# A spectral layer and a Sobel layer on Trainium2: the gradient's matmuls all in two 64-row halves, and the strips put aside in pairs

## The chip, the cores and the metric

The kernel runs on one core of one Trainium2 chip. The metric is the device time of one execution in microseconds; the number given for a kernel is the median of its runs. TensorE, VectorE, ScalarE, GpSimd and SyncE are PE, DVE, ACT, POOL and SP in the profile. Each has its own instruction stream, and they meet only through semaphores.

## What is computed

```python
x = x + spectral(group_norm(x), W)          # x: (8, 512, 512, 32) float32
x = x + gradient(group_norm(x))

def group_norm(v):                          # 16 groups of 2 channels
    mean and variance of each image's group over H, W and its two channels

def spectral(v, W):                         # W: (32, 32, 32, 32)
    low = rfft2(v, axes=(1, 2))[:, :32, :32, :]
    mixed = einsum('bxyc,xycd->bxyd', low, W)
    return irfft2(zero-padded mixed, s=(512, 512))

def gradient(v):
    p = average over the 3x3 neighbours that exist
    gx, gy = p convolved with the two 3x3 Sobel kernels (zero padding)
    return sqrt(gx * gx + gy * gy + 1e-6)
```

## The kernel before

There are three passes. The forward pass (`forward_pass`, from line 205) reads all of x once, sums what the norm needs and forms the low modes. The modes pass mixes the 32 x 32 modes with W and writes the result, split into a high and a low float32r part, to a tensor `mixed_modes` in HBM. The gradient pass (`gradient_pass`, from line 648) reads x a second time, adds the inverse transform `y`, forms the gradient's magnitude, adds it and stores the output. The change lies in the gradient pass alone.

**Tiling of the gradient pass.** A turn is one image and one half of the channels (16 of 32); there are 16 turns (`TURNS`). A turn has 9 tiles (`TILES`), a tile is two blocks of 32 image rows (28 of them valid), and a tile has 8 steps, one for each group of two channels. That makes 72 steps a turn and 1152 in all. The last 8 image rows of every image (the strips) are done at the end for all images together, in 16 more steps that have no inverse transform of their own. The 128 partitions of a tile are 4 phases of the image column (column modulo 4) by 32 rows.

**What one step does on each engine.** Steps are pipelined by lags (`LAG_...`): in the iteration of step s each engine works for several steps.
- PE: `y(s)`, eight matmuls of 64 rows by 32 columns into the two banks of `yps` (the trace shows 16 records for them); then `gradient(s-2)`, twelve matmuls: four of 64 rows by 128 columns (`sides(0)`), four of 128 rows (`taps` with all partitions), four of 64 rows (`sides(1)`), all 512 elements wide, into the two banks of `gps[s % 2]`. The data is `phi` (x rounded to float32r) and `plo` (the rest). The two halves of `sides` use different rows of the array and write different banks; the direction that each writes is swapped in `sides(1)`, which first waits for the semaphore `sides_done`.
- DVE: adds `yps` to x in `xb` (`add_y`, line 1121), forms `plo` (line 1129), adds the two squares (line 1138), adds mean and magnitude to x (`result`, line 1148).
- ACT: copies x to `phi` (line 1052), squares `gps` (line 1060), takes the root (line 1070).

`yps` is one buffer, so `y(s+1)` waits for `add_y(s)`. `gps`, `phi`, `plo`, `sq`, `ssum` and `mag` are double. In tile 0 the two blocks have different weights, and each 512-element matmul of the gradient is two of 256.

**Beside the steps.** Twice a tile (steps 1 and 5 of tiles 0 to 7) PE forms one channel of the next turn's `g_t` (`spread`, `make_g`, lines 898 and 899): four matmuls with all 128 rows, the high modes in rows 0 to 63 and the low ones in rows 64 to 127, after which ACT copies the result out of `mps` (`keep_g`, line 1025). POOL fetches the modes for it two channels ahead (`fetch`, line 859). In step 6 of each tile PE forms the columns beyond the image's edge of the next tile (`ghost_columns`, line 943) into `mps`, as soon as that tile's x is there (`x_in`), and ACT copies them into `xb` (line 1043). In the last tile of a turn, in each of its 8 steps, PE forms the strip's part of y (`put_aside`, line 918 into `mps`), ACT copies it to one of two buffers `aside` (line 1034), which it may do only when the DMAs out of that buffer two steps ago have landed (`strip_out`), and POOL issues four DMAs to `strip_y` in HBM (line 869).

**Order and queues.** The order on each engine is written out by hand in `emit` of each engine: PE has y, gradient, spread, put_aside, ghost_columns. SP's queue carries x in and out: when a tile's last `result` is done it issues the store of the tile (line 806), waits until it has landed and issues the eight loads of the tile after next but one into the same of the three slots (line 775). Turns 1 to 14 run in a hardware loop of seven rounds with two turns in each. `alone` marks a place in an engine's stream with a semaphore of its own and costs no wait.

## Time and profile before

| | us |
|---|---|
| median of 3 runs | 5017.93 |
| lowest and highest | 5013.53, 5020.41 |
| profiled execution | 5023.63 |
| its span, first to last instruction | 5022.1 |
| mean granted TensorE clock | 0.957 |

How to read it. The page of the profile gives busy time and share of the span for each engine, the span in 40 slices, the chain of work that ended last, and the costliest groups of instructions. The timeline lists instructions in order of time; neighbours with the same form are merged into one row, whose first number is the start of the first of them, the second the time until the last of them ends, and the count behind x. A matmul's end is modelled, so the distance between starts says more than a duration. In a form, 64\*128 is rows by columns of the array and 64x512 is the data. PEld is the weight load. Line numbers are those of the kernel before.

### The profile page before, as it was taken

To read this page: it belongs to the slowest core of one execution; us is meant where nothing else is said; L and a number is where in the kernel's file an instruction comes from. 1 tells how busy PE (TensorE), PEld (TensorE's weight loads), DVE (VectorE), ACT (ScalarE), POOL (GpSimd) and SP (SyncE) were. 2 spreads that over 40 slices of the span, in tenths; PEclk is the share of its full clock that TensorE was granted. 3 is DMA by queue.
4 is the path that set the end of the run, shared out by engine and by line. 5 is a ranking of instruction groups with operands and counts; after the bars stand their busy time and mean duration, and the time that the engine had idled before them with its cause. 6 is when DMAs were issued, how large, how long until landed. Compare 5 with 4: busy or idle time off the path is not lost.

```text
span 5022.1 us, 121780 instructions
## 1 busy us (share of the span) xinstructions
PE 4618.5 (92%) x41682; PEld 2361.8 (47%) x41682; DVE 3823.7 (76%) x5959; ACT 3101.6 (62%) x4554; POOL 458.9 (9%) x799
## 2 busy tenths in 40 slices
PE   6999993499999999999999999999999999999995
PEld 2333333355454545454545454545454545454542
DVE  5999985477878777868786878677868787877774
ACT  1222224377777677767776777677767776777664
POOL 2000000001010101010101010101010101010000
PEclk8999996699999999999999999999999999999997
DMA  9999980456666566656666667566656666666664
GB/s 303 381 383 383 392 334 12 128 133 156 155 152 163 136 161 148 159 138 157 152 157 141 157 146 162 134 162 145 156 139 156 155 155 146 157 147 161 158 141 95
DMA packets 199293, 891.09 MB, mean 177 GB/s; under 512 B 51505, under 2 KB 56050, under 8 KB 126994
## 3 DMA queue, kind: packets, MB, share of 16 engines
q1 hardware_dynamic: 173010, 858.87, 64.2%
q0 software_dynamic: 25664, 24.38, 2.3%
q8 instruction: 338, 5.54, 0.5%
q14 instruction: 281, 2.30, 0.2%
HBM read 601.98 MB, written 281.09 MB: 176 GB/s over the span
## 4 chain that ended last, share of the span: by engine, by line
PE 71%; DMA 4%; issue 3%; ACT 1%; DVE 1%; POOL 0%; SPq 0%; POOLq 0%; ACTq 0%; DVEq 0%
PE gps L971 54%; PE yps L918 13%; DMA strip_y<-aside 4%; PE mps L898 2%; PE mps L899 1%; PE mps L918 1%; PE mps L943 1%; DMA g_t<-strip_y 0%; DVE plo L1129 0%; ACT sq L1060 0%; ACT aside L1034 0%; ACT phi L1052 0%; POOL strip_y L869 0%; DVE xb L1121 0%; DMA first_modes<-mixed_modes 0%
## 5 line engine op out<-in xcount | busy, mean ns | idle before, releaser
L971 PE MATMUL gps<-phi,hmat 64*128 64x512 f32 (+3 forms) x7776 | 2059.2, 454 | 22.1 <-DVE plo L1129 11.1
L971 PE MATMUL gps<-plo,hmat 64*128 64x512 f32 (+3 forms) x7776 | 1694.8, 375 | 0.0
L971 PEld LDWEIGHTS gps<-phi,hmat 64*128 64x128 f32 (+1 forms) x7776 | 857.9, 188 | 1331.3 <-issue 1296.9
L1121 DVE TENSOR_TENSOR xb<-xb,yps 128x520 f32<-128x520 f32 x1152 | 803.9, 698 | 730.1 <-PE yps L918 703.5
L1060 ACT ACTIVATE sq<-gps 128x1024 f32<-128x1024 f32 x1168 | 1185.2, 1015 | 0.3 <-PE gps L971 0.3
L1052 ACT ACTIVATE phi<-xb 128x520 fp32r<-128x520 f32 x1168 | 758.8, 650 | 455.8 <-PE gps L971 432.8
L971 PEld LDWEIGHTS gps<-plo,hmat 64*128 64x128 f32 (+1 forms) x7776 | 955.2, 191 | 97.5
L1070 ACT ACTIVATE mag<-ssum,eps_t,gscale 128x512 f32<-128x512 f32 x1152 | 932.8, 810 | 22.7 <-DVE xb L1148 22.7
L1129 DVE TENSOR_TENSOR plo<-xb,phi 128x520 fp32r<-128x520 f32 x1168 | 811.5, 695 | 135.4 <-ACT phi L1052 135.4
L1138 DVE TENSOR_TENSOR ssum<-sq 128x512 f32<-128x512 f32 x1168 | 803.1, 688 | 105.1 <-ACT sq L1060 71.9
L1148 DVE SCALAR_TENSOR_TENSOR xb<-xb,mean,mag 128x516 f32<-128x516 f32 x1152 | 864.5, 750 | 0.0
L918 PE MATMUL yps<-g_t,eh_t 64*32 64x260 f32 x18432 | 816.6, 395 | 33.9 <-issue 19.2
L340 DVE BATCH_NORM_STATS2 bn<-xa 128x6 f32<-128x512 f32 x1024 | 615.7, 678 | 91.7 <-DMA xa<-x_dram 88.6
L274 PE MATMUL zps<-xa,fh_t 128*64 128x512 f32 x2048 | 473.7, 606 | 83.9 <-DMA xa<-x_dram 81.5
L859 POOL DMA_DIRECT2D stage<-mixed_modes x242 | 175.5, 725 | 2888.0 <-PE mps L899 2773.0
L314 ACT ACTIVATE zs<-zps 128x512 f32<-128x512 f32 x128 | 76.5, 598 | 516.3 <-PE zps L274 516.3
L1025 ACT ACTIVATE g_t<-mps 128x520 f32<-128x520 f32 x244 | 156.9, 643 | 379.1 <-PE mps L899 379.1
L918 PEld LDWEIGHTS yps<-g_t,eh_t 64*32 64x32 f32 x18432 | 234.2, 105 | 313.9 <-issue 252.9
L274 PEld LDWEIGHTS zps<-xa,fh_t 128*64 128x64 f32 x2048 | 175.1, 139 | 368.5 <-issue 365.1
L869 POOL DMA_DIRECT2D strip_y<-aside x512 | 257.5, 504 | 634.5 <-ACT aside L1034 579.0
L1034 ACT ACTIVATE aside<-mps 128x260 f32<-128x260 f32 x128 | 49.3, 385 | 228.6 <-DMA strip_y<-aside 135.3
L898 PE MATMUL mps<-ew_lo,stage 128*128 128x260 f32 x480 | 151.1, 336 | 0.0
(104 smaller groups left out, 1380.7 us busy)
## 6 DMA issues: line engine op xcount, KB each, us to landing
xb<-x_dram SPq DMA_DIRECT2D x1152, 256.0 KB, 5.9
xa<-x_dram SPq DMA_DIRECT2D x128, 2048.0 KB, 14.2
out_dram<-xb SPq DMA_DIRECT2D x576, 448.0 KB
stage<-mixed_modes POOLq DMA_DIRECT2D x242, 64.0 KB, 5.8
mixed_modes<-split SPq DMA_DIRECT2D x8, 1024.0 KB
strip_y<-aside POOLq DMA_DIRECT2D x512, 8.1 KB, 4.8
g_t<-strip_y SPq DMA_DIRECT2D x4, 1040.0 KB, 13.6
wt<-w_dram POOLq DMA_DIRECT2D x32, 128.0 KB, 11.8
```

The costliest lines, as they stand in the source:

```text
L274: last = nc.tensor.matmul(zps[j % ZRING][h * RI:(h + 1) * RI], fh_t[:, t], xa[:, j % XRING, t, h * 512:(h + 1) * 512], start=(t == 0), sto ...
L340: last = nc.vector.bn_stats(bn[:, k, g, i], v[:, :, :, GROUP * g:GROUP * (g + 1)])
L869: pool.dma_start(strip_y[n // (ROWS // STRIP), e, n % (ROWS // STRIP), :, g], aside[e * ROWS:e * ROWS + STRIP, g % 2]).then_inc(strip_out[ ...
L918: last = T.matmul(dst[e * ROWS:(e + 1) * ROWS], eh_t[rows, cols], g_columns(rows, parity, g, e), start=True, stop=True)
L971: last = T.matmul(gps[s.two][:, d].rearrange("p (r v) -> p r v", r=RB)[:, blocks], hmat[rows, v, d, near], part[rows, s.two, blocks, u * G ...
L1052: A.activation(wide(phi[:, s.two]), x_of(s), ACT.Copy).then_inc(hi_done, 1)
L1060: A.activation(sq[:, s.two], gps[s.two][:], ACT.Square).then_inc(sq_done, 1)
L1070: A.activation(mag[:, s.two, :, 0:UP * GROUP], ssum[:, s.two].rearrange("p (r v) -> p r v", r=RB), ACT.Sqrt, bias=eps_t[:], scale=gscale[: ...
L1121: V.tensor_tensor(x_of(s), x_of(s), wide(y), ALU.add).then_inc(x1_done, 1)
L1129: V.tensor_tensor(wide(plo[:, s.two]), x_of(s), wide(phi[:, s.two]).bitcast(F32), ALU.subtract).then_inc(lo_done, 1)
L1138: V.tensor_tensor(ssum[:, s.two], sq[:, s.two, 0], sq[:, s.two, 1], ALU.add).then_inc(sum_done, 1)
L1148: V.scalar_tensor_tensor(dst, dst, mean1[:, bass.ds(s.column, 1)], m.rearrange("p (u c) -> p u c", c=GROUP), ALU.add, ALU.add).then_inc(ou ...
```

## The change

All in the gradient pass:

- `half_gradient(s, turn)` takes the place of `gradient(s)`: the gradient of a step is now two halves of eight matmuls, each of 64 rows by 128 columns; also what had all 128 rows is now done by the two 64-row halves, in different banks. `first_half` runs at lag 2, `second_half`, with the banks swapped, at lag 3, so that a `y` lies between the two halves of one step. PE's order becomes y, put_aside, ghost_columns, second_half(s-3), first_half(s-2), spread.
- `phi` and `plo` have three buffers. ACT takes the root before the squares, the root's lag goes from 4 to 5 and that of the sum of squares from 3 to 4; DVE adds the squares before `add_y`.
- `make_g` has eight matmuls of 64 rows in place of four of 128. Both halves of the rows now need the high and the low modes: POOL fetches them with two DMAs for a channel into a new buffer `raw`, copies them itself to `stage` with each value twice (`twice`), and PE waits for that copy (`doubled`). The modes of the first turn come with eight DMAs in place of two. The channels are made in steps 0 and 4.
- The strips are put aside in pairs, in steps 0, 2, 4 and 7 of the last tile, behind y, into eight buffers `aside`; ACT waits only for the DMAs of the turn before. POOL issues four DMAs for each pair, 16 a turn in place of 32, and each carries two groups.
- The edge columns are four matmuls of 64 rows by 32 columns (the mode of y) in place of two of 64 by 64, behind y.

The core of the diff; `sides`, `taps` and `gradient` go, and waits and counts of the touched semaphores follow the new numbers:

```diff
-    LAG_HI, LAG_LO, LAG_GRAD, LAG_SQ, LAG_SUM, LAG_MAG, LAG_OUT = 1, 1, 2, 3, 3, 4, 5
+    LAG_HI, LAG_LO, LAG_FIRST, LAG_SECOND, LAG_SQ, LAG_SUM, LAG_MAG, LAG_OUT = 1, 1, 2, 3, 3, 4, 5, 5
+    PARTS = 3
-        phi = sb("phi", [P, 2, RB, SPAN], F32R, at=gr)
-        plo = sb("plo", [P, 2, RB, SPAN], F32R, at=gr)
+        phi = sb("phi", [P, PARTS, RB, SPAN], F32R, at=gr)
+        plo = sb("plo", [P, PARTS, RB, SPAN], F32R, at=gr)
-        aside = sb("aside", [P, 2, SPAN], at=gr)
+        aside = sb("aside", [P, HG, SPAN], at=gr)
...
# POOL
+                def twice(n, c):
+                    pool.wait_ge(staged[c % STAGES], 2 * 16 * (n * (CH // STAGES) + c // STAGES + 1))
+                    pool.wait_ge(g_ps, 2 * ((n + 1) * CH + c + 1 - STAGES))
+                    alone(pool, passed)
+                    nc.gpsimd.tensor_copy(stage[:, c % STAGES],
+                                          raw[:, c % STAGES, :, None, :].to_broadcast([P, 2, 2, 2 * MODES])).then_inc(doubled, 1)
+                    pool.wait_ge(doubled, n * CH + c + 1)
+                    alone(pool, passed)
...
                     for c in range(CH):
-                        pool.wait_ge(g_ps, (n + 1) * CH + c + 1)
-                        alone(pool, passed)
+                        twice(n, c)
                         fetch(n + 1 + following // CH, following % CH)
-                    for g in range(HG):
-                        put_aside(n, g)
+                    for pair in range(HG // 2):
+                        put_aside(n, pair)
...
# PE
+                    for part, table in ((1, ew_lo), (1, ew_hi), (0, ew_lo), (0, ew_hi)):
+                        for half in range(2):
+                            rows = slice(half * SIDE, (half + 1) * SIDE)
+                            last = T.matmul(dst[:, half, 0:HALF_G], modes[rows, part].rearrange("r t v -> r (t v)"),
+                                            table[rows, half * HALF_G:(half + 1) * HALF_G],
+                                            start=(part, table) == (1, ew_lo), stop=(part, table) == (0, ew_hi))
...
+                def half_gradient(s, turn):
+                    for part in (phi, plo):
+                        for near in range(2):
+                            for blocks, v in kinds:
+                                for half in range(2):
+                                    d, rows = (turn + half) % 2, slice(half * SIDE, (half + 1) * SIDE)
+                                    u = 1 if near == 0 else 2 - 2 * half
+                                    final = part is plo and near == 1 and blocks.stop == RB
+                                    last = T.matmul(
+                                        gps[s.two][:, d].rearrange("p (r v) -> p r v", r=RB)[:, blocks],
+                                        hmat[rows, v, d, near], part[rows, s.three, blocks, u * GROUP:(u + UP) * GROUP],
+                                        start=(turn == 0 and part is phi and near == 0 and blocks.start == 0),
+                                        stop=(turn == 1 and final))
+                                    if final:
+                                        last.then_inc(grad_done if turn else half_done, 1)
...
                     def emit(s, lagged):
                         if not s.strip:
                             y(s)
-                        gradient(lagged(LAG_GRAD))
-                        spread(s)
                         put_aside(s)
                         made = min(2 * s.tile + 2, CH) if not (isinstance(n, int) and n >= TURNS - 1) else 0
-                        ghost_columns(next_tile(s), (TURNS if isinstance(n, int) and n == TURNS else n + 1) * CH + made)
+                        ghost_columns(next_tile(s), s, (TURNS if isinstance(n, int) and n == TURNS else n + 1) * CH + made)
+                        second_half(lagged(LAG_SECOND))
+                        first_half(lagged(LAG_FIRST))
+                        spread(s)
...
# ACT
                         high_x(lagged(LAG_HI))
+                        magnitude(lagged(LAG_MAG))
                         squares(lagged(LAG_SQ))
-                        magnitude(lagged(LAG_MAG))
...
# DVE
+                        add_squares(lagged(LAG_SUM))
                         add_y(s)
                         low_x(lagged(LAG_LO))
-                        add_squares(lagged(LAG_SUM))
                         result(lagged(LAG_OUT))
```

## Rows read from the trace of the kernel before

**Rows 1.** The page: busy us, share of the span and instructions of each engine.
```profile
PE 4618.5 (92%) x41682; PEld 2361.8 (47%) x41682; DVE 3823.7 (76%) x5959; ACT 3101.6 (62%) x4554; POOL 458.9 (9%) x799
```
**Rows 2.** The chain that ended last, by time: start us, us, engine, tile, line, count.
```profile
984.04 0.68 PE yps L918 x16
...
2523.84 0.23 PE mps L943 x4
...
4911.36 1.05 PE yps L918 x16
```
**Rows 3.** Timeline of PE over one plain step: start us, us, what.
```profile
2501.02 0.67 PE L918 MATMUL yps<-g_t,eh_t 64*32 64x260 f32 x16
2501.62 0.50 PE L971 MATMUL gps<-phi,hmat 64*128 64x512 f32 x2
2501.95 0.40 PE L971 MATMUL gps<-plo,hmat 64*128 64x512 f32 x2
2502.28 0.73 PE L971 MATMUL gps<-phi,hmat 128*128 128x512 f32 x2
...
2503.41 0.50 PE L971 MATMUL gps<-phi,hmat 64*128 64x512 f32 x2
...
2504.07 0.67 PE L918 MATMUL yps<-g_t,eh_t 64*32 64x260 f32 x16
```
**Rows 4.** Timeline of PE in tile 0, narrow windows, so rows divide a group.
```profile
2713.10 0.50 PE L971 MATMUL gps<-phi,hmat 64*128 64x256 f32 x3
...
2713.32 0.28 PE L971 MATMUL gps<-phi,hmat 64*128 64x256 f32 x2
...
2713.56 0.28 PE L971 MATMUL gps<-plo,hmat 64*128 64x256 f32 x2
2713.77 0.39 PE L971 MATMUL gps<-phi,hmat 128*128 128x256 f32 x1
```
**Rows 5.** Timeline of PE, a channel of g and the y behind it.
```profile
2507.14 0.39 PE L898 MATMUL mps<-ew_lo,stage 128*128 128x260 f32 x1
...
2507.82 0.67 PE L918 MATMUL yps<-g_t,eh_t 64*32 64x260 f32 x16
```
**Rows 6.** Who waited for whom, 1100 to 4860 us: total us, times, longest.
```profile
ACT aside L1034 <- DMA strip_y<-aside: 129.9, 36, 5.3
```
**Rows 7.** Timeline of DVE at the first strip steps, where DVE never stands.
```profile
4923.10 0.69 DVE L1121 TENSOR_TENSOR xb<-xb,g_t 128x520 f32<-128x520 f32 x1
4923.71 0.69 DVE L1129 TENSOR_TENSOR plo<-xb,phi 128x520 fp32r<-128x520 f32 x1
4924.32 0.68 DVE L1138 TENSOR_TENSOR ssum<-sq 128x512 f32<-128x512 f32 x1
4924.92 0.75 DVE L1148 SCALAR_TENSOR_TENSOR xb<-xb,mean,mag 128x516 f32<-128x516 f32 x1
4925.59 0.69 DVE L1121 TENSOR_TENSOR xb<-xb,g_t 128x520 f32<-128x520 f32 x1
```
**Rows 8.** Two stretches: length, busy PE, PEld, DVE, ACT, POOL; clock, DMA share, GB/s.
```profile
2447.35:2654.30 206.95, 205.96 (x1972) 108.36 (x1970) 166.26 (x255) 155.48 (x224) 15.62 (x24) 1.00 0.67 156
2654.30:2692.90 38.60, 32.86 (x322) 16.02 (x321) 24.35 (x37) 23.27 (x39) 14.61 (x30) 0.93 0.59 138
```
**Rows 9.** Timeline of POOL: one strip's DMAs, and the first fetch behind a loop's end.
```profile
2675.78 2.27 POOL L869 DMA_DIRECT2D strip_y<-aside  x4 [0.18 <-issue]
...
2703.84 0.77 POOL L859 DMA_DIRECT2D stage<-mixed_modes  x1 [6.92 <-issue]
```
**Rows 10.** Timeline of SP's queue, and landing of line 775's loads.
```profile
2517.45 5.08 SPq L806 DMA_DIRECT2D out_dram<-xb  x4
2529.10 3.87 SPq L775 DMA_DIRECT2D xb<-x_dram  x8
...
DMA to landing us min/median/max: 3.2/5.8/9.2
```
**Rows 11.** The same chain at the head of the gradient pass.
```profile
964.56 7.50 DMA first_modes<-mixed_modes
```
## What the change does to the time: a prediction

> **What bounds the kernel now.** I read the busy times first, then the chain of work that ended last, then a single step on the timeline, and the waits last. PE is busy 92% of the span, DVE 76%, ACT 62% [rows 1]; between the first y at 984.04 us and the last at 4911.36 us the chain runs on PE nearly everywhere [rows 2]. So the gradient pass is 3927.3 us for 1151 distances between y and y, and what PE does in a step sets it. Forward and modes passes (984 us) and the tail behind the last y (some 111 us) lie outside and are nearly untouched.
>
> One plain step, by the starts of its groups [rows 3]: y at 2501.02, sides(0) at 2501.62, the four 128-row matmuls at 2502.28, sides(1) at 2503.41, the next y at 2504.07. That is 0.60 + 0.66 + 1.13 + 0.66 = 3.05 us. The reader should see how uneven the prices are. Four 128-row matmuls take 1.13 us, but two pairs of 64-row matmuls 0.66, 0.33 a pair, where a pair is as wide (512) as one 128-row matmul. The reason is the place at the edge of a mode: in tile 0, where a group is four pairs of 256, the pairs start at 2713.10, 2713.32, then two more by 2713.56, and the next mode at 2713.77 [rows 4]. So the gaps are 0.22, 0.12, 0.12, 0.21: the first and the last cost 0.1 more than those inside. With 512 elements the edge gaps are 0.33 [rows 3], and the inner ones follow from the 128-row group: (1.13 - 0.66) / 2 = 0.235, if its own edges cost 0.33 too. A step before has four changes of mode.
>
> **The change, part by part.**
>
> *Gradient in one mode.* Behind y come second_half(s-3) and first_half(s-2), sixteen matmuls in eight pairs of one mode without a break: two edge gaps and six inner ones, 0.66 + 6 x 0.235 = 2.07 us. With y's 0.60, which ends in a change of mode as now, a step is 2.67 us in place of 3.05. The number of elements that pass is the same: the saving is two changes of mode, 0.38 us. The wait on `sides_done` goes too; it was covered by the 128-row group and is worth nothing by itself, and its successor `half_done` refers to matmuls with a whole y behind them. The inner gap of a 512-wide pair is in no row of before. Two 256-wide pairs take 0.24 together [rows 4], and one 512-wide pair passes as much with one start fewer, so some 0.22 is its floor; the edge's 0.33 is its ceiling. I take 0.235, between the floor and the two pairs; 0.22 would give a step of 2.58.
>
> Here a rule of the Trainium skill speaks against the change. Rows 4 show that a 64-row pair follows another at 0.12 us on the same rows of the array, so its weights were loaded while the pair ahead was still running. The page "TensorE: Matmul & The Clock Gate", section "Part 3: Packing small matmuls — row/col tiling", says that a weight load overlaps with running matmuls only when its row group differs, and in the new order every second matmul uses the same row group. By that rule the pitch would be that of the edge, and the sum the one of the first rival below; the trace disagrees with it for the 256-wide pairs.
>
> *Channels of g.* Now four matmuls in 2507.82 - 2507.14 = 0.68 us with edges of their own [rows 5]; then four pairs of 260 in the same mode behind first_half, 4 x 0.12 = 0.48. There are 240.
>
> *Edge columns.* Now 0.23 us [rows 2], a mode of their own; then 32-element matmuls in y's mode. Between 0 and 0.23; I take 0.06, as there is no edge. There are 143.
>
> *Strips.* They run in y's mode before and after. Eight a turn, each at most a y (0.60) and by its half number of records nearer 0.40; then four pairs, each as many records as y, at most 0.60, say 0.50. That is 51 us and 32 us in all turns.
>
> *Waits of the strips.* ACT waited 129.9 us for the DMAs out of `aside`, 36 times, up to 5.3 us [rows 6], and squares, phi and the rest stood behind it. With eight buffers it waits only for the turn before, which is over by 200 us. What PE saves is what stood on its path. Before: 1151 x 3.05 = 3511, channels 240 x 0.68 = 163, edges 143 x 0.23 = 33, strips 51, together 3758; 3927 - 3758 = 169 us are stalls and irregular steps, 10.6 a turn. Nearly all lie at the turn's end: 38.60 us for the nine steps from 2654.30 [rows 8], where 9 x 3.05 + 0.23 + 8 x 0.4 = 30.9 would do, and the granted clock falls to 0.93 there. The loop's end has a part that stays, a break of 3 to 7 us in the streams (POOL's is 6.92 [rows 9]). I give the strips' waits 90 of the 169 (between 60 and 130) and leave 79.
>
> *The new copy on POOL.* `twice` is in POOL's queue behind the strips' DMAs, and now PE needs it for the first channel in step 0 of a turn. Queued behind PE's wait are the y of step 1 and everything after. The last pair is copied by ACT about 0.8 us into step 0 (ACT reaches it behind the squares), four DMA issues take 2.27 us [rows 9], the copy itself is in no row: between 0.1 and 2 us, I take 1, as POOL's own longest instruction has 0.77. So the copy is ready at 4.1 us, and PE wants it at 2.67: 1.5 us, at eight turns 12 us. At the seven loop ends POOL's break is in front of it; PE and DVE have breaks too, so I count 3 us, 21 in all. Together 33 us, between 0 and 120.
>
> *Order on ACT and DVE, three buffers.* Costs nothing if the step stays over their own pace. DVE without a stand takes 4925.59 - 4923.10 = 2.49 us for its four instructions [rows 7], ACT's busy time is 155.48 / 63 = 2.47 us a step with the channels in it [rows 8]. The new mean step is (8 x 2.67 + 2 x 0.48 + 0.06) / 8 = 2.80 us, so DVE has a tenth left and the cover is thin. With the two squares added ahead of add_y, y(s+1) waits for both; x is ready at about 1.6 us into the step and is wanted at 2.67.
>
> *Load of x.* The edge columns wait for the next tile's x and now stand in front of both halves. A store is issued at 2517.45, the loads at 2529.10 for 3.87 us, landing 5.8 us (up to 9.2) after issue [rows 10]: 21 us, 25 at worst. The new order has ten steps and 3 channels from the step whose `result` starts the store to the one that needs x, less 2.8 and plus 0.6: 10 x 2.67 + 1.44 - 2.2 = 26 us. It fits, by 1 to 5 us.
>
> *Head and tail.* The first modes come as twice the bytes in eight DMAs: 7.50 us [rows 11] become up to 15, +8. The longer lag: +2.
>
> **The sum.** 1151 x 2.67 = 3073; channels 240 x 0.48 = 115; edges 9; strips 32; stalls 79 + 33 = 112: 3341 us for 3927, 586 less. With +10 for head and tail, 576 less. The profiled execution took 5023.63 us, 1.5 of it outside its span of 5022.1; 5023.6 - 576 = 4447.6. The median of the runs is 5.7 below the profiled one, so I forecast 4442 us.
>
> **The rivals.**
>
> *Weights not loaded ahead (slower than before).* If a pair's weights wait for the pair in front on the same rows, each pair takes the 0.33 of `sides` [rows 3]. The step is then 0.60 + 8 x 0.33 = 3.24, channels 4 x 0.22 = 0.88: 3729 + 211 + 9 + 32 + 112 = 4093, with +10 176 more than before, 5194 us. It decides from a mean pitch of (3.05 + 0.12) / 8, about 0.32, on: there the 576 us are used up. For it speaks that every 512-wide pair so far takes 0.33; against it rows 4, where only the first and the last do. 4%.
>
> *The halves not side by side (it doesn't do what it says).* If halves of different rows ran one after the other, sixteen matmuls would take 16 x 0.235 + 0.2 = 4.0 us, and the kernel over 6000. In rows 3 two matmuls of one pair start in one row and the pair has the time of one. 1%.
>
> *DVE becomes the bound.* If its four instructions, with their waits on ACT and PE between them, don't overlap at their ends any more, they cost their durations, 0.69 + 0.69 + 0.68 + 0.75 = 2.81 [rows 7], in every step; channels and edges hide beside. 1151 x 2.81 + 32 + 112 = 3378, +37: 4479. With waits of 0.05 in each, 4535. For it speaks the slack of a tenth; against it that DVE's instructions have a lag of one or more to each other. The page "GPSIMD Engine Reference", section "8. Key points", says that GpSimd shares its SBUF interfaces with VectorE and contends with DVE instructions with two SBUF inputs, as three of the four are; no row shows POOL at such a copy. 16%.
>
> *The turn's head and x.* If POOL's copy, the loop's break and the lower clock after it add up to 10 us a turn in place of 2, or x comes 1 us late in each of 143 tiles, 120 to 143 us come on top: 4562 to 4585. 14%.
>
> **How the numbers follow.** The forecast as summed has 65%: 4442, its own range 4380 to 4500 (inner gap 0.22 gives -100 at most, half of which I count; stalls 40 either way). DVE 16%, turn's head and x 14%, the first two rivals 5%. The range from 4370 to 4560 leaves out those two, most of the fourth case and the forecast's ends. About 0.2% is what a measurement can tell from no change. Faster: 0.94; within 0.2%: 0.01; slower: 0.05.
>
> **What would show it right or wrong.** On the timeline of the changed kernel eight pairs should stand between y and y with phi, plo, phi, plo starting about 0.50 apart (two pairs each), and y to y 2.67 us. A y to y of 3.2 is the first rival. DVE should stand some tenths of a us in a step for PE; if instead PE's y waits for DVE's line of add_y, DVE is the bound. The wait of ACT's `aside` for a DMA should be gone. PE's wait for POOL's copy should appear once a turn, 1 to 5 us. A wait of the edge columns for the load of x would be the fourth case.

## The result, and the profile after the change

The changed kernel takes 4723.96 us (4694.97 to 4755.32) where the kernel before takes 5015.73: a ratio of 0.942 (95% interval 0.936 to 0.948). It is faster by 292 us, about half of the 576 forecast, and lies outside the range of 4370 to 4560. The profiled execution took 4694.97 us with a span of 4693.4. It also scatters over 60 us, where the kernel before scatters over 7 in its four runs beside it and over 34 in all its runs (4992.75 to 5027.02). One run each of e13, e14 and e15 below is over 1.5% above the fastest of its kernel and counts as slow; their medians are of the other three.

The page and the chain of waits, cut as [rows 1] and with the same columns:

```profile
PE 4122.4 (88%) x48474; PEld 2563.2 (55%) x48474; DVE 3815.7 (81%) x5959; ACT 3137.7 (67%) x4490; POOL 549.0 (12%) x1025
...
PE 69%; issue 6%; DMA 1%; SPq 1%; ACT 0%; DVE 0%; POOL 0%; POOLq 0%; ACTq 0%; DVEq 0%
```

PE's share has fallen from 92% to 88%, though nothing else has become the bound: DVE has 81%, ACT 67%. In the chain "issue" stands with 6%, time in which PE waited for nothing that the profile names; the kernel before has 3% of it. The same chain over five steps (start us, us, what):

```profile
2498.32 2.05 PE gps L994 x15
2500.37 0.59 PE yps L935 x16
2500.97 0.05 PE mps L968 x7
2501.02 2.06 PE gps L994 x14
2503.08 0.60 PE yps L935 x16
2503.68 1.12 PE gps L994 x7
2504.80 1.11 issue
2505.91 1.20 PE gps L994 x7
2507.11 0.60 PE yps L935 x16
2507.71 2.08 PE gps L994 x16
2509.78 0.48 PE mps L913 x8
```

The undisturbed step is as forecast: y 0.60, gradient 2.07, a channel of g 0.48, edge columns 0.05. What wasn't forecast is the line in the middle: 1.11 us in which PE does nothing between two pairs of one gradient. The profile names no data, no bank and no semaphore that it waited for. That it has no instruction is the reading that the runs below test. Such a break costs more than itself when it is longer. The chain 40 us later, and the windows around it (length, busy PE, PEld, DVE, ACT, POOL, granted clock, DMA share, GB/s):

```profile
2542.63 0.39 PE mps L935 x2
2543.02 2.68 issue
2545.70 0.67 PE mps L935 x14
2546.37 3.62 PE gps L994 x16
2549.99 0.60 PE yps L935 x16
```

```profile
2536.60:2541.96 5.36, 5.36 (x80) 3.20 (x58) 4.85 (x8) 4.56 (x7) 3.08 (x7) 1.00 1.03 220
2541.96:2546.30 4.34, 1.66 (x35) 0.58 (x34) 2.77 (x5) 1.52 (x3) 0.91 (x2) 1.00 0.41 91
2546.30:2551.70 5.40, 5.40 (x48) 3.68 (x44) 1.70 (x3) 2.77 (x4) 1.01 (x2) 0.68 0.86 206
```

PE stood 2.68 us, and then the granted clock was 0.68 over 5.4 us, a mixture of the full 2.4 GHz and the half, 1.2 GHz. The gradient took 3.62 us in place of 2.07. So the break cost 2.68 + 1.55 us.

Who waited for whom on PE, 1100 to 4600 us (total us, times, longest), of the changed kernel and then of the one before (1100 to 4860 us):

```profile
PE yps L935 <- issue: 78.1, 46, 9.3
...
PE mps L913 <- POOL stage L873: 49.8, 13, 8.0
PE mps L935 <- issue: 44.4, 18, 3.5
PE gps L994 <- issue: 42.7, 28, 4.1
...
PE mps L968 <- DMA xb<-x_dram: 0.4, 1, 0.4
```

```profile
PE mps L918 <- issue: 27.7, 23, 2.1
PE yps L918 <- issue: 19.2, 6, 3.4
```

With the two smaller lines of after (9.5 and 8.0) PE's waits for "issue" are 183 us, against some 50 before.

**Where instructions come from.** The page of the profile counts, among what the 16 DMA engines move, a queue of packets that carry instructions (packets, MB, share of the 16 engines); in the kernel before this queue, q8, has 338 packets with 5.54 MB:

```profile
q8 instruction: 388, 6.36, 0.6%
```

6.36 MB in 388 packets is 16 KB each. In a run below, 18432 more instructions on PE bring 78 more such packets, 236 instructions in each, so they are PE's; I call one a block. I took the start of each such packet from the trace, which is when its transfer begins and not when it was asked for (that stands in no trace), and set it beside PE's breaks. The break of 1.11 us above ends 2.46 us after a packet started (2503.45), that of 2.68 us ends 2.60 us after one (2543.10). Counting the breaks of PE over 0.15 us between the first and the last y, and those that end 2.0 to 3.6 us behind the start of a block, gives the table on which the rest of this text rests. "Low clock" is the time from 990 us to the kernel's end with a granted clock under 0.9, breaks included.

```
kernel                              first to   breaks  behind    blocks  low
                                    last y us  us      a block us        clock us
before                              3927.8      87.0    25.7     323     220
after                               3596.8     241.2   194.5     373     262
after, stores cut (e1)              3557.2     218.4   162.3     372      284
after, loads and stores cut (e7)    3301.8      57.0    14.7     372     100
after, paced (e5)                   3386.9     108.1    70.9     372     134
before, paced (e12)                 3827.1      36.3    21.1     323     104
before, strips in pairs (e11)       3807.5      44.9    28.6     322      120
before, both (e18)                  3798.4      41.3    20.3     323      110
after + 16 small instr. (e8)        3449.8     128.4    86.7     450     150
after, paced, POOL, small (e17)     3343.3      57.2    28.4     450     115
```

So the stretch became 331 us shorter, and PE's breaks in it 154 us longer; those behind a block alone grew by 169. Chance doesn't explain the neighbourhood: in the changed kernel the times 2.0 to 3.6 us behind a block's start are 17% of all time and hold 81% of the breaks. In e7 they are 17% too and hold 26%. 100 of 354 blocks between 1100 and 4500 us come late like this, with a break of over 0.3 us, and 68 of the 100 start 6 to 8 us behind the last issue of a batch of x's transfers (a batch is a tile's four stores or eight loads).

### The profile page after: what moved, and what is told of

Read it like the earlier page. It is cut to its first block, busy times and chain, and to the rows that moved or that the text cites. A ratio compares the mean times of both kernels' runs of the same rounds, so it can differ in the third digit from the quotient of the medians.

```text
span 4693.4 us, 136611 instructions
## 1 busy us (share of the span) xinstructions
PE 4122.4 (88%) x48474; PEld 2563.2 (55%) x48474; DVE 3815.7 (81%) x5959; ACT 3137.7 (67%) x4490; POOL 549.0 (12%) x1025
## 3 DMA queue, kind: packets, MB, share of 16 engines
q8 instruction: 388, 6.36, 0.6%
## 4 chain that ended last, share of the span: by engine, by line
PE 69%; issue 6%; DMA 1%; SPq 1%; ACT 0%; DVE 0%; POOL 0%; POOLq 0%; ACTq 0%; DVEq 0%
PE gps L994 50%; PE yps L935 15%; PE mps L913 3%; PE mps L935 1%; DMA strip_y<-aside 0%; DMA g_t<-strip_y 0%; DMA out_dram<-xb 0%; SPq L808 0%; ACT aside L1062 0%; PE mps L968 0%; DMA xb<-x_dram 0%; SPq L833 0%; DMA first_modes<-mixed_modes 0%; SPq L778 0%; POOL stage L873 0%
## 5 line engine op out<-in xcount | busy, mean ns | idle before, releaser
L994 PE MATMUL gps<-phi,hmat 64*128 64x512 f32 (+1 forms) x10368 | 1636.9, 400 | 20.8 <-issue 15.3
L994 PE MATMUL gps<-plo,hmat 64*128 64x512 f32 (+1 forms) x10368 | 1519.6, 375 | 31.4 <-issue 31.3
L994 PEld LDWEIGHTS gps<-phi,hmat 64*128 64x128 f32 x10368 | 869.6, 189 | 559.1 <-issue 464.1
L994 PEld LDWEIGHTS gps<-plo,hmat 64*128 64x128 f32 x10368 | 962.7, 189 | 220.1 <-issue 43.9
L1080 ACT ACTIVATE phi<-xb 128x520 fp32r<-128x520 f32 x1168 | 780.4, 668 | 15.8 <-issue 13.1
L935 PEld LDWEIGHTS yps<-g_t,eh_t 64*32 64x32 f32 x18432 | 215.9, 105 | 451.2 <-issue 408.1
L873 POOL CAST stage<-raw 128x256 fp32r<-128x256 f32 x240 | 109.6, 457 | 1874.2 <-PE mps L913 1677.3
L865 POOL DMA_DIRECT2D raw<-mixed_modes x484 | 284.3, 592 | 194.9 <-POOL stage L873 191.0
L885 POOL DMA_DIRECT2D strip_y<-aside x256 | 129.3, 506 | 1038.9 <-ACT aside L1062 809.6
L913 PE MATMUL mps<-ew_lo,stage 64*128 64x260 f32 x960 | 136.7, 292 | 59.6 <-POOL stage L873 49.8
```

Source lines behind the costliest of these rows:

```text
L865: pool.dma_start(raw[half * SIDE:(half + 1) * SIDE, c % STAGES], src.rearrange("r t d v -> r (t d) v")).then_inc(staged[c % STAGES], 16)
L935: last = T.matmul(dst[e * ROWS:(e + 1) * ROWS], eh_t[rows, cols], g_columns(rows, parity, g, e), start=True, stop=True)
L994: last = T.matmul(gps[s.two][:, d].rearrange("p (r v) -> p r v", r=RB)[:, blocks], hmat[rows, v, d, near], part[rows, s.three, blocks, u * ...
L1080: A.activation(wide(phi[:, s.three]), x_of(s), ACT.Copy).then_inc(hi_done, 1)
```

## The experiments

Two explanations were on the table at first. **Fetch behind transfers**: a block of instructions waits in the DMA engines behind the loads and stores of x, and PE runs dry meanwhile. **Instruction rate**: the new step has more instructions in less time (a plain step has 32 matmul records and as many weight loads in 2.67 us, where it had 28 in 3.05), and blocks come late because they are used up sooner. Others joined them: POOL's copy, and the relation of the blocks to the transfers in time.

### Taking transfers away

**e1_small_stores.** The stores of the tiles are cut to 2 of 28 rows, so most of the output stays unwritten.

```diff
-    dst = out[n, row:row + RB * VALID, e, :].rearrange(...)
-    sp.dma_start(dst, xb[first:first + VALID, slot, :, 1:1 + UP, :])...
+    dst = out[n, row:row + RB * VALID, e, :].rearrange(...)[0:2]
+    sp.dma_start(dst, xb[first:first + 2, slot, :, 1:1 + UP, :])...
```

> The changed kernel, but each store of a tile carries 2 of its 28 rows a phase (so most of the output stays unwritten). Theory A (PE runs out of instructions: the DMA that fetches the next 16 KB of PE's instructions waits behind queued transfers of x): about a third of the 100 late fetches of the changed kernel began 6 us or more behind a store's issue; they should go, PE's gaps between the first and the last y fall from 241 us to some 150, and the time from 4724 to 4580 to 4650 us. Theory B (PE's gaps are waits for ACT, DVE or POOL): the stores are on nobody's path, 4700 to 4755 us, gaps as before.

Measured: 4669.31 us (4655.04 to 4686.65), ratio 0.933 (0.929 to 0.936), 55 less than the changed kernel. In the trace the late blocks behind a batch of stores go from 42 to 1, but those behind loads rise from 58 to 71. PE's breaks fall only from 241.2 to 218.4 us, not to the 150 expected, and the time lies between what the two theories had named. The stores do delay blocks, and without them other blocks meet the loads. The loads had to go as well.

**e7_no_traffic.** Stores and loads of the tiles both cut to 2 rows a piece, behind the first three tiles.

```diff
+    count = ROWS if first else 2
-    sp.dma_start(xb[e * ROWS:(e + 1) * ROWS, ...], x[n, row:row + ROWS, e, :]...)
+    sp.dma_start(xb[e * ROWS:e * ROWS + count, ...], x[n, row:row + count, e, :]...)
...
-    sp.dma_start(dst, xb[first:first + VALID, slot, :, 1:1 + UP, :])...
+    sp.dma_start(dst, xb[first:first + 2, slot, :, 1:1 + UP, :])...
```

> The changed kernel, but behind the first tiles each load brings 2 of its 32 rows and each store takes 2 of 28 (so the output is not the reference's). Instructions and waits are the same. Theory A: hardly any transfer stands in front of a fetch; PE's gaps between first and last y fall from 241 us to 20 to 80, all at the turns' ends, and the time to 4460 to 4530 us. Rival (fetches late by themselves): the gaps stay over 150 and the time over 4600.

Measured: 4397.65 us (4392.54 to 4408.76), ratio 0.877 (0.875 to 0.879). The breaks behind a block are 14.7 us where they were 194.5. PE's instructions are the same, to the number (x48474 on both pages), and the DMA engines' share between 1200 and 4300 us is 0.09 for 0.71 (length, busy PE, PEld, DVE, ACT, POOL, clock, DMA share, GB/s; the changed kernel first):

```profile
1200.00:4300.00 3100.00, 2902.81 (x37277) 1909.01 (x37274) 2599.07 (x3983) 2470.63 (x3511) 472.71 (x884) 0.97 0.71 167
```

```profile
1200.00:4300.00 3100.00, 3046.60 (x40318) 2019.95 (x40316) 2813.42 (x4324) 2670.69 (x3799) 486.31 (x911) 0.99 0.09 22
```

In the same 3100 us PE does 40318 matmuls in place of 37277. The time is 326 us less, below the 4460 to 4530 expected, so the transfers account for more than the missing gain (4724 - 4442 = 282 us).

### Spreading the transfers

**e5_paced.** The same bytes, but in place of one burst the first three of a load's eight pieces go at once and the others two a step, as `y_done` grows, and a store's four pieces go one a step.

```diff
-def load(n, k):
+def load(n, k, step=None):
...
+    if step is not None and r * PH + e >= 3:
+        sp.wait_ge(y_done, step + 3 + (r * PH + e - 3) // 2)
...
+    if e and not (isinstance(n, int) and n == TURNS - 1):
+        sp.wait_ge(y_done, n * STEPS + (k + 1) * HG + 5 + e)
```

> The changed kernel with SP's transfers of x spread out: the second to fourth part of a tile's store wait for one more y each, and the fourth to eighth of its loads for y of later steps, two loads a step. Same bytes, same DMAs. Theory A (an instruction fetch waits behind the queue of x's packets): the queue is two to three parts deep in place of four and eight, so fewer fetches come late, PE's gaps behind fetches fall from 195 us to under 120 and the time to 4600 to 4680 us. Rival (the fetch is slow by itself, or late for a reason in PE): 4700 to 4760 us. If x itself comes too late by the spreading, PE's edge columns wait for the DMA of xb and the time rises above 4760.

Measured: 4482.83 us (4476.20 to 4491.23), ratio 0.893 (0.891 to 0.895): 241 less than the changed kernel, with every byte moved. Breaks behind a block fall from 194.5 to 70.9 us, time at a low clock from 262 to 134 us. PE's waits (as above, 1100 to 4400 us):

```profile
PE yps L939 <- issue: 34.6, 23, 4.8
PE mps L917 <- POOL stage L877: 18.6, 11, 3.0
PE mps L972 <- issue: 16.0, 2, 15.6
PE gps L998 <- issue: 15.5, 15, 4.0
PE mps L939 <- issue: 8.3, 11, 2.2
PE mps L972 <- DMA xb<-x_dram: 6.6, 8, 1.1
```

The 183 us of "issue" are 75 now, 15.6 of them one wait of the edge columns 20 us ahead of the last y. The last line is the price of pacing: x comes later, 6.6 us in all. The time is below the 4600 to 4680 expected.

**e16_paced_wider.** Stores of e5 one step later, with the POOL order of e4 below.

```diff
-    sp.wait_ge(y_done, n * STEPS + (k + 1) * HG + 5 + e)
+    sp.wait_ge(y_done, n * STEPS + (k + 1) * HG + 6 + e)
```

> Spread transfers and POOL's copy first (4472 us), with the second to fourth part of a store one y later each, so that the first two parts don't stand together. 36 of the 45 fetches still late began within 6 us of a store's part. If that queue is their cause, gaps behind fetches fall from 76 to under 50 us and the time to 4430 to 4460. If x comes too late now, PE's edge columns wait and the time rises above 4490.

Measured: 4576.46 us (4564.95 to 4591.12), ratio 0.912 (0.910 to 0.915), 104 more than the narrower pacing with the same order on POOL (e9). That misses the 4430 to 4460 expected. The edge columns now wait for x:

```profile
PE mps L976 <- DMA xb<-x_dram: 23.4, 12, 3.3
```

and the breaks behind a block are back at 146.8 us. A store that ends a step later keeps the load behind it in SP's queue. The waits for x are under a quarter of the 104 us; the breaks behind blocks are the larger part (76.1 in e9). So more spreading isn't better: one step decides over 100 us.

**e12_before_paced.** The pacing of e5 on the kernel before.

```diff
+    if step is not None and r * PH + e >= 3:
+        sp.wait_ge(y_done, step + 3 + (r * PH + e - 3) // 2)
...
+        sp.wait_ge(y_done, n * STEPS + (k + 1) * HG + 5 + e)
```

> The kernel before with x's transfers spread out in the same way. Its fetches come late in few places (26 us of gaps). Theory A: 10 to 30 us less than 5016, so the gain of 241 us on the changed kernel is a cost that the change had brought in. Rival (spreading helps the engines' access to SBUF, or x's own arrival, in either kernel): 100 us less or more.

Measured: 4925.80 us (4919.95 to 4929.28), ratio 0.984 (0.981 to 0.987), 88 less than before, between the 10 to 30 of theory A and the 100 of its rival. The kernel before was losing time to its transfers as well, but hardly to fetches: its breaks behind a block only fall from 25.7 to 21.1 us. Some 59 of the 88 us are at the turn's end, where the nine steps up to the next turn's first y go from a mean of 36.5 us to 32.6 (15 turn ends). ACT's wait for the strips' DMAs falls, though the pairs aren't in this kernel (before: [rows 6]):

```profile
ACT aside L1038 <- DMA strip_y<-aside: 42.8, 22, 8.2
```

### The strips' part alone

**e11_before_pairs.** Only the strips' part of the change, on the kernel before.

```diff
-    aside = sb("aside", [P, 2, SPAN], at=gr)
+    aside = sb("aside", [P, HG, SPAN], at=gr)
...
+    pairs = {0: 0, 2: 1, 4: 2, 7: 3}
+    return pairs.get(s.g) if s.tile == TILES - 1 and not s.strip else None
...
-    inverse_h(mps[:, 0, 0:SPAN], slice(0, SIDE), s.parity, s.g, BLOCKS)...
+    for half in range(2):
+        rows = slice(half * SIDE, (half + 1) * SIDE)
+        inverse_h(mps[:, half, 0:SPAN], rows, s.parity, 2 * pair + half, BLOCKS)...
```

> The kernel before with the strips' part of the change alone: pairs, eight buffers, waits on the DMAs of the turn before. The prediction put 90 us on the waits and 19 on PE's own part, of 5016. So 4900 to 4935 if that term is right. If the breaks in the instruction streams at the turn's end stand in the place of the waits, 4960 to 5000.

Measured: 4909.01 us (4905.68 to 4912.42), ratio 0.980 (0.977 to 0.983): 105 less. The prediction had 19 for PE's strips and 90 for ACT's waits, 109 together. The nine steps at a turn's end go from 36.5 us to 31.4, which is 76 of the 105.

**e18_before_pairs_paced.** e11 with e12's pacing.

```diff
+    aside = sb("aside", [P, HG, SPAN], at=gr)
...
+        sp.wait_ge(y_done, step + 3 + (r * PH + e - 3) // 2)
```

> The kernel before with the strips in pairs (alone 4909 us, 105 less) and x's transfers spread out (alone 4926 us, 88 less). If the two gains are of different places, 5014 - 105 - 88 = 4820 to 4830 us; if both had hidden the same stalls, over 4870. The rest of the change (gradient, g and edge columns in one mode) is then worth this time less 4483: the prediction's terms are 438 + 48 + 24 less 21 to 33 for POOL's copy, some 480, and less 10 for the head. Under 400 would say that a term of the step is too large; the step itself measures 2.67 us against 3.05.

Measured: 4898.80 us (4896.82 to 4902.07), ratio 0.978 (0.974 to 0.981), 117 less than before and not 105 + 88. The two remove the same stalls: the nine steps at the turn's end are 31.2 us with both, and by the prediction's terms they would be 9 x 3.05 + 0.23 + 4 x 0.5 = 29.7 without any stall, so little was left to take there. This is also the control for e5: once the pairs are in, pacing is worth 10 us on the kernel before (4909 to 4899) and 241 on the changed one, which has the pairs too. With both of them on either side, the rest of the change (mode, channels, edge columns, POOL's copy, ghosts) is worth 4898.80 - 4482.83 = 416 us.

### More instructions

**e2_before_16more** and **e3_after_8more.** Increments of an unused semaphore in PE's stream, 16 a step on the kernel before and 8 on the changed one.

```diff
+    for _ in range(16):      # 8 in the second
+        pe.sem_inc(padded, 1)
```

> The kernel before with 16 further semaphore increments on PE in each step (nobody waits for them). It brings PE's instructions per us to about those of the changed kernel. Theory A: fetches go from 323 to about 400, the gaps of PE that end 2 to 3.6 us behind a fetch's start grow from 26 us to 100 or more, and the time goes from 5016 to 5080 to 5250 us. Theory B: an increment costs PE's sequencer some 0.05 us, 0.8 us of a step of 3.05 that has room, so 5016 to 5040 us and gaps as before.

> The changed kernel with 8 further semaphore increments on PE in each step. Theory A: a tenth more instructions, a tenth more fetches, PE's gaps behind fetches grow from 195 us to 260 or more, the time to 4780 to 4900 us. Theory B: nothing to wait for is added, 4710 to 4760 us.

Measured: 8772.07 us (8754.81 to 8786.18), ratio 1.750, and 5449.95 us (5446.16 to 5452.49), ratio 1.087. These say nothing of fetching. In the trace an increment lasts the 0.05 us that e2's theory B had assumed, but the increments follow each other on PE at 0.151 us, so 16 of them are 2.4 us in which no matmul is issued, and in the first kernel the granted clock fell too (1200 to 7300 us, columns as above):

```profile
1200.00:7300.00 6100.00, 4391.62 (x28918) 2202.33 (x28919) 2385.03 (x3654) 2249.01 (x3275) 357.11 (x619) 0.71 0.34 78
```

The instrument measured itself. A group of four tiny matmuls took its place: 64 x 32 by 32 columns, in y's mode, into columns of `yps` that nobody reads. They are 16 instructions a step in the trace with their weight loads, for 0.04 us of PE's time a step.

**e6_before_tiny** and **e8_after_tiny.**

```diff
+    for half in range(2):
+        for o in range(2):
+            at, rows = o * ROWS, slice(half * SIDE, (half + 1) * SIDE)
+            T.matmul(yps[at:at + ROWS, half, 320:320 + RB * CH],
+                     ghost_t[rows, o * ROWS:(o + 1) * ROWS], ghost_t[rows, 0:RB * CH], ...)
```

> The kernel before with four further matmuls of 64 x 32 with 32 elements ahead of each y, in y's mode, results unused: 16 more instructions in PE's stream a step, without a semaphore among them. In the changed kernel such a group costs a step 0.04 us more. Theory A: PE reads a 16 KB block every 10 us in place of 12, as in the changed kernel; beside the 0.04 to 0.06 x 1151 = 46 to 69 us, gaps behind fetches grow from 26 to 100 us or more: 5013 becomes 5130 to 5250. Rival: only the 46 to 69 us, 5060 to 5085.

> The changed kernel with the same four tiny matmuls ahead of each y. 16 instructions more a step. Theory A: a block every 8 us; beside 46 to 69 us the gaps behind fetches grow from 195 us to 350 or more: 4724 becomes 4900 to 5100. Rival: 4770 to 4800.

Measured: 5061.80 us (5059.51 to 5068.67), ratio 1.009 (1.007 to 1.010), and 4571.79 us (4552.40 to 4600.80), ratio 0.913 (0.910 to 0.916). On the kernel before, 78 blocks more go with 44 us more, about what the matmuls themselves take (1152 x 0.04 = 46); the breaks behind a block rise from 25.7 to 48.2 us. On the changed kernel the same matmuls make it **152 us faster**, and the breaks behind a block fall from 194.5 to 86.7 us. More instructions at the same transfers gave less time lost behind blocks, so the instruction rate by itself isn't the cause.

**e13_half_dose, e14_double_dose, e15_shift_128.** Perhaps the blocks keep step with the transfers: a block starts every 10.0 us (median) in the changed kernel, and a store is followed by a load 11.4 us later. That is theory L in what follows. Half the dose (8 instructions a step), twice the dose (32), and 128 instructions once ahead of the first turn, which shifts all that follows by about half a block.

```diff
-        for o in range(2):
+        for o in range(1):                  # e13
...
+        for o in (0, 1, 0, 1):              # e14
...
+    for _ in range(8):                      # e15, ahead of turn 0
+        for half in range(2): ...           # the same four matmuls, into gps[1]
```

> The changed kernel with two tiny matmuls (8 instructions) ahead of each y; four (16 instructions) had brought 4724 to 4572. Theory L (a lock: x's batches come each 11.4 us, PE's blocks last 10 us, and a fetch that waited for a batch puts the next into the next batch; shorter blocks break it): between, 4600 to 4690 us. Theory N (any change of the stream moves the late fetches about, by chance): anywhere from 4550 to 4760, in no order with the dose.

> The changed kernel with eight tiny matmuls (32 instructions) ahead of each y: a block lasts 6.9 us. Array time 0.1 x 1151 = 115 us over the changed kernel. Theory L: the lock stays broken, gaps behind fetches under 90 us, 4600 to 4660 us. If shorter blocks let a fetch come late more often (theory A's rate after all, behind a minimum), over 4700.

> The changed kernel with 32 tiny matmuls once, ahead of the first turn: every 16 KB block of PE's stream starts 128 instructions, half a block, elsewhere; nothing else changes and the steps stay as they are. Theory L: the lock forms anew whatever the start, 4700 to 4760 us. Theory N: the late fetches fall elsewhere, the time moves by more than 30 us to either side.

Measured: 4679.30 us (4669.77 to 4679.42), ratio 0.933 (0.930 to 0.935); 4840.18 us (4795.35 to 4843.78), 0.968 (0.964 to 0.972); 4764.68 us (4735.35 to 4776.54), 0.950 (0.945 to 0.954). By dose 0, 8, 16, 32: 4724, 4679, 4572, 4840. Of these 16 is best. The shift alone is 41 us slower than no dose, with ranges that overlap, so its effect on the time isn't shown. The breaks behind a block are 194.5, 181.5, 86.7 and 190.1 us by dose. Twice the dose adds some 115 us of matmuls by its expectation's estimate; less these it stands where no dose does (4725), which speaks against theory L. A rate that matters behind a minimum, the other case of that expectation, isn't excluded by it.

**The late blocks keep their places in the code.** Turns 1 to 14 are seven rounds through the same 144 steps of code, and the same blocks are read in each. In the changed kernel all breaks behind a block in these turns stand in 23 of the 144 steps, and thirteen of the 23 have one in five or more of the seven rounds. Step 4 of the last tile has one in each of the 14 turns, 41 us in all. With the code shifted by half a block (e15; the profiled execution took 4829.41 us, so only the places are read from it) eleven steps have one in all seven rounds, and none of them is among the thirteen. Nor do the steps lie anywhere in a tile: 121 of 137 batches of stores are issued in step 4, 132 of 135 batches of loads in steps 7, 0 and 1, and steps 4, 5, 7, 0 and 1 hold 166 of the 194.5 us. So what matters is less how two rhythms beat than where the end of a block stands in the code: a block that is fetched in a step just behind the issue of a batch comes late, round after round. That is read from the traces; no run has placed the blocks so that they all miss the batches.

One place is different. The last step of a round, where the loop goes back, has a break behind a block at all six returns whether there are transfers or not: 19.2 us in the kernel before, 13.8 in the changed one, 20.4 in e5 and 11.7 in e7. Of the kernel before's 25.7 us only 6.5 are elsewhere; of the changed kernel's 194.5 it is 181.

### POOL's copy, and the best version

**e4_copy_first** and **e9_paced_copy_first.** POOL makes the next turn's first channel ahead of the strips' DMAs; the second has the pacing of e5 too.

```diff
+    if not (isinstance(n, int) and n >= TURNS - 2):
+        twice(n + 1, 0)
+        fetch(n + 2 + STAGES // CH, STAGES % CH)
     for pair in range(HG // 2):
         put_aside(n, pair)
```

> The changed kernel, but POOL makes its copy of the next turn's first channel before it puts the strips aside, so that PE never waits for it at a turn's head. In the changed kernel PE waited 49.8 us for it in 13 waits. If that time is on the path, 4724 falls by 40 to 70 us, to 4655 to 4685. If the engines' own breaks at the loop's end stand in its place, it falls by under 20 us.

> Both mends on the changed kernel: x's transfers spread out as in the run that took 4483 us, and POOL's copy ahead of the strips (alone it gave 31 us of 4724, little more than the runs scatter). If PE's wait for that copy is on the path by itself, 4483 falls by 25 to 50 us, to 4433 to 4458. If the breaks at the loop's end take its place, 4470 to 4490.

Measured: 4693.06 us (4682.67 to 4728.97), ratio 0.938 (0.934 to 0.943), 31 less, with ranges that overlap those of the changed kernel; and 4472.48 us (4464.31 to 4475.59), 0.892 (0.890 to 0.895), 10 less than e5. The line that PE waits for POOL's stage (49.8 us in the changed kernel, 18.6 in e5) is gone in both, while the waits for "issue" in e4 grow from 183 to 206 us. So the copy cost 10 to 31 us; the forecast of 33 was of the right size.

**e10_paced_tiny** and **e17_paced_first_tiny.** The small matmuls on e5, and on e9.

```diff
+        sp.wait_ge(y_done, step + 3 + (r * PH + e - 3) // 2)
...
+        twice(n + 1, 0)                     # e17 alone
...
+    T.matmul(yps[at:at + ROWS, half, 320:320 + RB * CH], ...)
```

> Spread transfers, and four tiny matmuls ahead of each y. On the unpaced kernel the tiny matmuls had brought 4724 down to 4572, against every expectation. Theory A1: they did so by shifting when PE's fetches fall against x's batches; with the batches gone there is nothing to gain, and the 46 us for the 16 instructions are left: 4520 to 4545. Theory A2: the tiny matmuls help PE in another way (clock, order of the queue): 4483 falls to 4350 to 4450.

> Spread transfers, POOL's copy first, and four tiny matmuls ahead of each y. If the tiny matmuls only move the late fetches about, their 46 us and what they move cancel as they did on the spread kernel: 4450 to 4490, no clear difference to 4472. A gain of over 30 us would say that they do something of their own.

Measured: 4468.05 us (4465.29 to 4473.04), ratio 0.892 (0.889 to 0.894), and 4444.52 us (4440.45 to 4445.07), ratio 0.887 (0.884 to 0.889). The second beats both kernels, by 11.4% the one before and by 279 us the changed one, and scatters over 5 us. The waits of PE in it (1100 to 4400 us):

```profile
PE mps L976 <- issue: 43.1, 4, 20.9
PE yps L989 <- issue: 19.1, 6, 4.7
PE gps L1007 <- issue: 4.0, 7, 1.0
```

Two of the four waits in the first line, 20.9 and 18.0 us, stand just ahead of and just behind the last y.

The small matmuls take 46 us of PE and give 28 on balance here. Breaks behind a block fall from 76.1 us (e9) to 28.4, 19.1 of them at the loop's end; the blocks have other places in the code, as in e8. That this kernel lands within 3 us of the forecast proves nothing for it: the forecast named other stalls.

## Why the prediction was wrong, step by step

**The mechanism and its terms were right.** The step is 2.67 us in the median of all distances from y to y that are plain (2.65 to 2.70), against 2.67 forecast; with a channel of g 3.13 to 3.14, so a channel is the 0.48 forecast. On PE's timeline of the changed kernel (start us, us) eight pairs stand between y and y, two in a row (x4, as a pair is two matmuls). Two inner pairs are 0.47 apart, 0.235 each; the first two and the last two, with an edge each, are 0.56 = 0.33 + 0.235:

```profile
2500.95 0.73 PE L994 MATMUL gps<-phi,hmat 64*128 64x512 f32 x4
...
2501.51 0.63 PE L994 MATMUL gps<-plo,hmat 64*128 64x512 f32 x4
...
2501.98 0.63 PE L994 MATMUL gps<-phi,hmat 64*128 64x512 f32 x4
...
2502.45 0.63 PE L994 MATMUL gps<-plo,hmat 64*128 64x512 f32 x4
...
2503.01 0.67 PE L935 MATMUL yps<-g_t,eh_t 64*32 64x260 f32 x16
```

That decides the place where a page spoke against the change. The Trainium skill, "TensorE: Matmul & The Clock Gate", section "Part 3: Packing small matmuls — row/col tiling", lets a weight load overlap running matmuls only if its row group differs; here every pair has the row groups of the pair ahead, and the pitch is 0.235 us, not the 0.33 of an edge. The trace disagrees for 512-wide pairs as for 256-wide ones. (The same section also lets loads into a background weight buffer go ahead, which would fit the trace.) The first two rivals have fallen with it.

**Strips and their waits:** 105 us measured alone, 109 forecast. **Edge columns:** 0.04 to 0.05 us each, 0.06 forecast. **A slip that changed nothing:** the first rival's bound is written as (3.05 + 0.12) / 8, which is 0.40; its 0.32 comes out with y's 0.60 taken off first. **Head:** the first y is at 992.8 us, 8.8 later than [rows 2]; 8 forecast. **POOL's copy:** its wait is 49.8 us in the changed kernel, forecast 33; the copy itself takes 0.46 us, not 1 (group of line 873: count, busy us, mean ns, idle):

```profile
L873 POOL CAST stage<-raw 128x256 fp32r<-128x256 f32 x240 | 109.6, 457 | 1874.2 <-PE mps L913 1677.3
```

Part of the 49.8 us is a consequence: once the transfers are spread, with POOL's order unchanged, it is 18.6, and 29.6 without transfers (e7). **DVE as the bound (16%)** didn't happen: at 81% it waits for PE's y (259.0 us). **x late (in the fourth rival)** didn't either, with 0.4 us at the edge columns.

**The step that failed is the term for stalls.** The sum had 79 + 33 = 112 us for everything that isn't a matmul. By the same sum the measured stretch leaves 3596.8 - 1151 x 2.67 - 240 x 0.48 - 143 x 0.045 - 32 = 3596.8 - 3227 = 370 us. It was taken from the kernel before as a remainder that only shrinks: 169 less 90. I read that remainder as strips' waits and loop ends. The trace of before had more to say. Its 169 us are 87.0 us of breaks and up to 71 us for 143 us at a low clock outside them, and "nearly all at the turn's end" was too strong: the mean of 15 turn ends is 36.5 us and not the 38.60 of the one I showed, so 84 of the 169 lie there. 49.6 us of "issue" stood in PE's waits, and 25.7 us of its breaks lie behind a block. I had costed every semaphore that the faster PE would meet, and not the supply of its instructions. In the changed kernel 194.5 us of breaks lie behind a block. Of the 370 us the breaks are 241.2, and 178 us of the stretch at a low clock outside the breaks lose at most half, 89. 40 us stay unaccounted for.

**That blocks come late because of x's transfers** is shown by e7 (the same instructions, without transfers: 326 us less) and e5 (the same bytes, spread: 241 less, where the control e18 against e11 gives 10). That a block waits in a queue behind their packets is the natural reading; no trace shows when it was asked for. That it isn't the number of instructions alone is shown by e8. The Trainium skill, "Runtime: NRT & Kernel Launch", section "Instruction fetch mechanics", says that blocks of 16 KiB, which it puts at 256 instructions, are fetched by a DMA queue of the sequencer's own while it runs the current one, and that the cost of crossing a block is mostly hidden. The size agrees with the packets here, and the number about (236); the hiding doesn't, with 194.5 us behind 373 blocks, 0.52 us each. In e7, without the bursts, it does: 14.7 us behind 372. The time between the start of a block's transfer and PE's going on is about 2.5 us in the two examples, while PE had 1.35 us of work left at 2503.45 (until 2504.80).

**What it would have needed.** With transfers spread, the stretch is 3386.9 us (e5), 46 over the 3341 of the sum; the whole kernel is 4482.83, 41 over 4442 and inside the range. The rest of the change was then worth 416 us where its terms come to 1151 x 0.38 + 48 + 24 - 33 - 10 = 466; the missing 50 us are as large as the difference of the breaks behind blocks, 70.9 in e5 and 20.3 in e18.

**What stays open:** the late blocks' places follow from where blocks end in the code and where batches are issued, but no rule that I had foretold the time. e13 and e16 show that 8 instructions a step or one step of a store move it by 45 to 104 us. The 40 us above are open too.

## What to carry to other kernels

Before a faster instruction stream is costed, read the "issue" lines in PE's waits and the instruction queue on the page: here PE took a block every 10 us, and bursts of bulk transfers delay it. Where they show, spread the bulk transfers over the steps with waits on progress, as long as their data still comes in time; it costs no instruction on the fast engine and gave 241 us of 4724 here. And a remainder of stalls isn't carried over to the new kernel as a number: name what is in it first, since two edits that cure the same stall (strips in pairs, pacing) don't add. In a loop, ask which steps have a break in every round: 8 instructions that compute nothing moved this kernel by 45 us, so a comparison of two versions holds tens of us that come from where the blocks fall.

## What the hardware showed that I had not expected

- A block of PE's instructions (16 KB, some 240 of them) goes through the DMA engines that move the data. In the changed kernel 100 of 354 blocks came late; two of them stopped PE for 1.11 and 2.68 us.
- A break of 2.68 us was followed by 5.4 us at a granted clock of 0.68; the gradient behind it took 3.62 us and not 2.07.
- Stand-alone semaphore increments on PE follow each other at 0.151 us; eight a step cost the changed kernel 726 us.
- Four 64 x 32 matmuls of 32 columns, in the mode of their neighbours, cost 0.04 us a step, and made the changed kernel 152 us faster, with the breaks behind a block down from 194.5 to 86.7 us.
- 64-row pairs of 512 elements on one pair of row groups run at 0.235 us a pair, without a price for loading weights over the pair ahead.
- The late blocks are the same ones in each round of a loop: two of 144 steps had one in all seven rounds and cost 41 us, and half a block's shift of the code moved them to other steps. The loop's return costs 12 to 20 us in six returns, with or without transfers.
- POOL's copy and DVE hold each other up, if DVE reads two operands from SBUF; in the changed kernel the one that starts second is the longer. There the four sums of squares that shared over 0.3 us with a copy took 0.85 to 0.88 us and not 0.69, and three of the copies, which had begun under a DVE instruction with two SBUF operands, took 0.69 to 0.72 us (alone 0.40). `add_y`, with one operand in PSUM, keeps its 0.69 to 0.70 us in all eleven such cases. "GPSIMD Engine Reference" of the Trainium skill, section "8. Key points", says that they contend, and the trace agrees. It costs nothing here, as DVE isn't the bound. The rows show one pair of each kind:

```profile
2568.46 0.46 POOL L873 CAST stage<-raw 128x256 fp32r<-128x256 f32 x1 [5.76 <-issue]
2568.57 0.88 DVE L1166 TENSOR_TENSOR ssum<-sq 128x512 f32<-128x512 f32 x1
...
2799.51 0.70 DVE L1149 TENSOR_TENSOR xb<-xb,yps 128x520 f32<-128x520 f32 x1 [0.75 <-PE yps L935]
...
2799.65 0.41 POOL L873 CAST stage<-raw 128x256 fp32r<-128x256 f32 x1 [1.64 <-DMA raw<-mixed_modes]
```
